# Steps of the deviation chain spread over the turn, the value bias moved, and the query distances placed ahead of the mixing products

## What was changed

The value bias is no longer added to V on VectorE; ScalarE copies V, and VectorE adds the bias, multiplied by the kernels' sum, to the right sides (`bvz`, `zv`). The deviation comes from `bn_aggr` per row, a first guess in one step and three refinements, as single steps placed between other steps of the turn. The query projection's low parts are placed between the parts of the right sides, and the norms, clamps and exponential products are reordered. In the lists of TensorE, ScalarE and VectorE the query distances and turned kernels stand ahead of the mixing products, or of the steps that go with them. In the output phase the deviation steps are spread between the copies of the hidden layer, and `add_bias` has one more wait. Cut to its core:

```diff
+        weights_loads += [(a["bvz"][h % hpc * slots:(h % hpc + 1) * slots, h // hpc, 0:DA],
+                           ins["bv"][:, h * DA:(h + 1) * DA].broadcast_to([slots, DA])) for h in range(HA)]
...
+            ve.tensor_scalar(a["bvz"][:, :, 0:DA], a["bvz"][:, :, 0:DA], t.reg[:, 1:2], None, ALU.mult)
...
-def inverse_deviation(ve, x, ST, RS, made, part, between=None):
...
+def rsqrt_steps(rows):
+    return rows + 12
+def inverse_deviation(ve, x, ST, RS, made, n):
+    rows = ST.shape[1]
+    y, neg, v, w = (RS[:, i, :] for i in range(4))
+    MV = RS[:, 4:6, :].rearrange("p a r -> p r a")
+    if n < rows:
+        ve.bn_aggr(MV[:, n, :], ST[:, n, :]).then_inc(made.sem, 1)
+        return
+    ve.wait_ge(made.sem, made.upto(x, n - 1))
+    if n == rows:
+        ve.tensor_scalar(v, MV[:, :, 1], EPS, None, ALU.add).then_inc(made.sem, 1)
+    elif n == rows + 1:
+        ve.tensor_scalar(y.bitcast(I32), v.bitcast(I32), -0.5, float(RSQRT_SEED), ALU.mult, ALU.add)\
+            .then_inc(made.sem, 1)
+    elif n == rows + 11:
+        ve.scalar_tensor_tensor(out=neg, in0=MV[:, :, 0], scalar=-1.0, in1=y, op0=ALU.mult, op1=ALU.mult)\
+            .then_inc(made.sem, 1)
+    elif (n - rows - 2) % 3 == 0:
+        ve.tensor_tensor(w, y, y, ALU.mult).then_inc(made.sem, 1)
+    elif (n - rows - 2) % 3 == 1:
+        ve.scalar_tensor_tensor(out=w, in0=w, scalar=-0.5, in1=v, op0=ALU.mult, op1=ALU.mult).then_inc(made.sem, 1)
+    else:
+        ve.scalar_tensor_tensor(out=y, in0=w, scalar=1.5, in1=y, op0=ALU.add, op1=ALU.mult).then_inc(made.sem, 1)
...
@@ -478,11 +476,13 @@
         PQ = sb("pq", [P, 2, CH, T])
         PN = sb("pn", [P, NT, CH * P])
         ZM = sb("zm", [P, CZ, hpc, R])
+        ZV = sb("zv", [P, CZ, R])
         Z = sb("z", [P, 2, CH, R])
         W = sb("w", [P, 2, CH, slots])
 
-        order = ([("kv", 0, 2), ("kv", 1, 2), ("q", 0, 2), ("den", 0, 2), ("num", 0, 2)]
-                 + [("cq", i, 5) for i in range(CH)] + [("t", i, 5) for i in range(NT * TB)]
+        mixing = [("den", 0, 2), ("num", 0, 2)]
+        queries = [("cq", i, 5) for i in range(CH)] + [("t", i, 5) for i in range(NT * TB)]
+        order = ([("kv", 0, 2), ("kv", 1, 2), ("q", 0, 2)] + (queries + mixing if solver else mixing + queries)
                  + [("xt", 0, 4), ("xt", 1, 4)] + [("z", i, 5) for i in range(ZB)]
                  + [("ak", 0, 4), ("ak", 1, 4), ("aq", 0, 4), ("aq", 1, 4), ("h", 0, 2)]
                  + [("v", i, 4) for i in range(NT)] + [("ck", i, 4) for i in range(CH)])
...
@@ -835,6 +836,14 @@
                             .then_inc(square_high[stage].sem, 1)
                 return step
 
+            def take_v(x):
+                for i in range(NT):
+                    act.wait_ge(ready["v"].sem, ready["v"].upto(x, i))
+                    if x.follows(2):
+                        act.wait_ge(ready["z"].sem, ready["z"].upto(x, back=2))
+                    act.activation(VA[:, x.par, i, :, 0:DA], ring.bank("v", i)[:, 0:M].rearrange("p (h d) -> p h d", h=HA),
+                                   ACT.Copy).then_inc(free["v"].sem, 1)
+
             def kernels_k(x):
                 for i in range(CH):
                     act.wait_ge(free["ck"].sem, free["ck"].upto(x, i))
@@ -862,12 +871,12 @@
                     act.wait_ge(b_low, len(pairs))
 
             if CH == 2:
-                pipeline(act, [(2, exp_k), (2, exp_q), (4, norm2), (5, kernels_k), (3, norm1), (4, take_xt),
-                               (5, kernels_q), (4, take("ak")), (4, take("aq")), (0, split_x), (0, high_weights)],
+                pipeline(act, [(2, exp_k), (2, exp_q), (5, kernels_k), (4, norm2), (5, kernels_q), (3, norm1),
+                               (4, take_xt), (4, take("ak")), (4, take("aq")), (0, split_x), (4, take_v), (0, high_weights)],
                          peel=8)
...
-            def stats(part):
-                def step(x):
-                    if part == 0:
+            def stats(x):
+                if not (isinstance(x.s, int) and x.s == N):
+                    ve.wait_ge(ready["h"].sem, ready["h"].upto(x))
+                    for i in range(2):
+                        ve.bn_stats(ST[:, i, :], ring.bank("h")[:, i * M:(i + 1) * M]).then_inc(stat1.sem, 1)
+
+            def deviation(n):
+                def step(x):
+                    if n == 0:
                         if not (isinstance(x.s, int) and x.s == N):
-                            ve.wait_ge(ready["h"].sem, ready["h"].upto(x))
-                            for i in range(2):
-                                ve.bn_stats(ST[:, i, :], ring.bank("h")[:, i * M:(i + 1) * M])\
-                                    .then_inc(stat1.sem, 1)
                             ve.wait_ge(stat1.sem, stat1.upto(x))
                         if x.follows(1):
                             ve.wait_ge(stat2.sem, stat2.upto(x, back=1))
@@ -993,8 +1004,9 @@
                             ve.wait_ge(free["h"].sem, free["h"].upto(x, back=1))
                         if x.follows(2):
                             ve.wait_ge(xn_made.sem, xn_made.upto(x, back=2))
-                    weave = solver and x.s + (3 if part == 2 else 2) >= 17
-                    inverse_deviation(ve, x, ST, RS, rs_made, part, weave and solver.every(2, ve, 0))
+                    if solver and n % 2 and x.s >= 14:
+                        solver.advance(1, ve, 0)
+                    inverse_deviation(ve, x, ST, RS, rs_made, n)
                 return step
 
             def solve_rest(x):
...
-            def take_v(i):
-                def step(x):
-                    ve.wait_ge(ready["v"].sem, ready["v"].upto(x, i))
-                    if x.follows(2):
-                        ve.wait_ge(ready["z"].sem, ready["z"].upto(x, back=2))
-                    ve.tensor_tensor(VA[:, x.par, i, :, 0:DA],
-                                     ring.bank("v", i)[:, 0:M].rearrange("p (h d) -> p h d", h=HA),
-                                     bv[:, :].rearrange("p (h d) -> p h d", h=HA), ALU.add).then_inc(free["v"].sem, 1)
-                return step
-
-            def clamp(stage):
+            def low(stage, i):
+                dst, bias, width, used = (KT, ba["k"], TL, "ck") if stage == "ak" else (QT, ba["q"], T, "cq")
+
+                def step(x):
+                    ve.wait_ge(high[stage].sem, high[stage].upto(x, i))
...
+            def landmark_norm(i):
+                def step(x):
+                    ve.wait_ge(ready["ck"].sem, ready["ck"].upto(x, i))
+                    ve.tensor_tensor_reduce(LD[:, i, :], ring.bank("ck", i)[:, T:TL], t.diag[:, :], 1.0, 0.0,
+                                            ALU.mult, ALU.add, LN[:, i:i + 1]).then_inc(ln_made.sem, 1)
+                return step
+
+            def clamp(stage, i):
                 width = TL if stage == "ck" else T
...
+            def right_sides(i, part):
+                def step(x):
+                    own = Z[:, x.par, i * CZ:(i + 1) * CZ, :]
+                    if part == 0:
+                        ve.wait_ge(ready["z"].sem, ready["z"].upto(x, i))
+                        if i:
+                            ve.wait_ge(zr_made.sem, zr_made.upto(x, i - 1))
+                        elif x.follows(1):
+                            ve.wait_ge(zr_made.sem, zr_made.upto(x, back=1))
+                        ve.tensor_tensor(ZM[:, :, :, :],
+                                         ring.bank("z", i)[:, 0:CZ * hpc * R].rearrange("p (c h r) -> p c h r", c=CZ, h=hpc),
+                                         t.bz[:, :, :].unsqueeze(1).broadcast_to([P, CZ, hpc, R]), ALU.mult)\
+                            .then_inc(free["z"].sem, 1)
+                    elif part == 1:
+                        ve.wait_ge(free["z"].sem, free["z"].upto(x, i))
+                        if x.follows(2):
+                            ve.wait_ge(z_stored[x.par], dma_count(x, back=2))
+                        ve.tensor_reduce(own, ZM[:, :, :, :].rearrange("p c h r -> p c r h"), AX_X, ALU.add)\
+                            .then_inc(zr_made.sem, 1)
+                    elif part == 2:
+                        ve.wait_ge(zr_made.sem, zr_made.upto(x, i))
+                        if i:
+                            ve.wait_ge(z_made.sem, z_made.upto(x, i - 1))
+                        elif x.follows(1):
+                            ve.wait_ge(z_made.sem, z_made.upto(x, back=1))
+                        ve.tensor_tensor(ZV[:, :, :], BVZ[:, i * CZ:(i + 1) * CZ, :],
+                                         own[:, :, DA:R].broadcast_to([P, CZ, R]), ALU.mult).then_inc(zv_made.sem, 1)
+                    else:
+                        ve.wait_ge(zv_made.sem, zv_made.upto(x, i))
+                        ve.scalar_tensor_tensor(out=own, in0=own, scalar=t.reg[:, 1:2], in1=ZV[:, :, :],
+                                                op0=ALU.mult, op1=ALU.add).then_inc(z_made.sem, 1)
+                return step
...
```

(148 more changed lines are left out.)

10 lines of the change are left out of this document (2 added, 8 removed).

## The program it belongs to

```python
ek = exp(k); num = einsum('ts,nsd->ntd', ew, ek * v); den = einsum('ts,nsd->ntd', ew, ek)   # mixing
h = (sigmoid(q) * num / den) @ out_w + out_b + flatten(x)
h = layernorm(h) * ln_g + ln_b
h = concatenate([h, txt])                                  # 384 tokens x 256
n = layernorm(h)
Q, K, V = n @ Wq.T + bq, n @ Wk.T + bk, n @ Wv.T + bv      # 16 heads of 16
C_Q = maximum(|Q|^2 + |landmarks|^2 - 2 Q.landmarks, 0)    # query distances
Phi_Q = exp(-C_Q / temperature)
Z = [Phi_K.T @ V, sum of Phi_K]                            # right sides of the systems
Y = solve(exp(-W / temperature) + 1e-6 * eye, Z)
h = h + (Phi_Q @ Y, divided by its last column) @ Wo.T + bo
h = h + ffn(layernorm(h))                                  # two layers, each with gated low-rank experts
```

## Baseline

| | |
|---|---|
| median of three runs | 1765.64 us (1763.42 to 1767.68) |
| profiled execution: its own time | 1764.64 us |
| profiled execution: span | 1761.7 us |
| TensorE matmul busy | 1633.5 us (93%) |
| TensorE weight loads busy (they overlap the matmuls) | 1589.2 us (90%) |
| VectorE busy | 1429.0 us (81%) |
| ScalarE busy | 811.3 us (46%) |
| GpSimd busy | 428.0 us (24%) |
| mean granted TensorE clock | 0.986 of full speed |

### Profiler output for the unedited kernel

The page is one execution under the profiler, slowest core; times in us unless marked ns, Lnnn a source line. Parts: engine busy times, 40 slices in busy tenths (PEclk is TensorE's granted clock), DMA queues, the critical chain, the costliest instruction groups (busy, mean ns, idle before and its releaser), DMA issues. The chain is left out here.

```text
span 1761.7 us, 34823 instructions
## 1 busy us (share of the span) xinstructions
PE 1633.5 (93%) x11116; PEld 1589.2 (90%) x11116; DVE 1429.0 (81%) x4553; ACT 811.3 (46%) x1584; POOL 428.0 (24%) x534
## 2 busy tenths in 40 slices
PE   1699999999999999998599999999999999999997
PEld 1599999999999999997599999999999999999997
DVE  2588888888889988987688889889888887777773
ACT  2466666667666666655233333333333333333331
POOL 1344344344344443443301101101011010110100
PEclk9999999999999999998699999999999999999998
DMA  4212122222122221211200101101111011010110
GB/s 125 81 55 69 45 60 67 73 64 58 46 67 73 64 67 44 78 32 42 74 29 29 55 29 64 55 27 55 46 39 55 27 55 57 28 55 28 54 37 20
DMA packets 73292, 93.79 MB, mean 53 GB/s; under 512 B 31822, under 2 KB 51344, under 8 KB 73200
## 3 DMA queue, kind: packets, MB, share of 16 engines
q1 hardware_dynamic: 71616, 91.05, 17.1%
q10 hardware_dynamic: 1584, 1.77, 0.4%
HBM read 53.41 MB, written 39.39 MB: 53 GB/s over the span
## 5 line engine op out<-in xcount | busy, mean ns | idle before, releaser
L409 PE MATMUL bank<-w,b_hid 128*128 128x284 f32 x2304 | 334.5, 299 | 9.3 <-DVE b_hid L1687 8.6
L409 PEld LDWEIGHTS bank<-w,b_hid 128*128 128x128 f32 x2304 | 311.8, 189 | 17.2 <-DVE b_hid L1687 15.3
L409 PE MATMUL bank<-b_xt,w 128*128 128x384 f32 x1536 | 316.8, 341 | 0.0
L409 PEld LDWEIGHTS bank<-b_xt,w 128*128 128x128 f32 x1536 | 267.2, 188 | 0.0
L1610 ACT ACTIVATE b_hid<-bank 128x384 fp32r<-128x384 f32 x256 | 126.0, 492 | 257.1 <-PE bank L1545 257.0
L1644 POOL TENSOR_TENSOR b_yy<-b_yl,bz 128x272 f32<-128x272 f32 x32 | 23.8, 744 | 687.5 <-DMA b_yl<-y_spill 687.5
L1687 DVE SCALAR_TENSOR_TENSOR b_hid<-bank,b_hid 128x384 fp32r<-128x384 f32 x256 | 133.7, 551 | 19.7 <-ACT b_hid L1610 18.8
L907 POOL TENSOR_TENSOR a_ks<-a_kw,a_ks 128x400 fp32r<-128x400 f32 x64 | 102.7, 1605 | 158.8 <-ACT a_ks L834 158.8
L662 PE MATMUL bank<-a_ew,a_ek 128*128 128x256 f32 x512 | 119.5, 387 | 14.6 <-ACT a_ek L785 14.6
L662 PEld LDWEIGHTS bank<-a_ew,a_ek 128*128 128x128 f32 x512 | 97.3, 195 | 28.1 <-ACT a_ek L785 15.3
L1061 DVE TENSOR_SCALAR a_ck<-bank,a_ln 128x384 f32<-128x384 f32 (+1 forms) x128 | 80.1, 626 | 43.2 <-PE bank L732 39.8
(11 more groups left out here) (221 smaller groups left out, 3913.8 us busy)
## 6 DMA issues: line engine op xcount, KB each, us to landing
a_x<-in_x SPq DMA_DIRECT2D x64, 256.0 KB, 3.9
h_spill<-a_h SPq DMA_DIRECT2D x32, 384.0 KB, 4.2
pq_spill<-a_pq SPq DMA_DIRECT2D x32, 384.0 KB, 4.2
b_pq<-pq_spill SPq DMA_DIRECT2D x32, 384.0 KB, 3.4
b_h<-h_spill SPq DMA_DIRECT2D x32, 384.0 KB, 3.8
out<-b_out SPq DMA_DIRECT2D x32, 384.0 KB, 2.5
a_h<-in_txt SPq DMA_DIRECT2D x32, 128.0 KB, 2.0
a_pk<-in_w SPq DMA_DIRECT2D x1, 568.0 KB, 3.6
```

The lines of the kernel that those rows point to most:

```text
L409: mm = pe.matmul(out, a, b, start=start and n == 0, stop=stop and n == len(passes) - 1)
```

## A guess before measuring

The prediction took TensorE to set the pace in the steady part of the systems phase, stopping once a turn at the first key distance. Its terms summed as 1765.6 - 4 - 3 - 3 + 2 = 1757.6, say 1758 us, within 1746 to 1771.

## Measured

Change in run time: -0.27%.

| | before | changed |
|---|---|---|
| median | 1765.95 us (12 runs) | 1761.22 us (12 runs) |
| ratio of the changed kernel to before | | 0.9973, 95% interval 0.9961 to 0.9985 |
| profiled execution: time, span | 1764.64 us, 1761.7 us | 1756.04 us, 1754.3 us |
| VectorE, ScalarE busy | 1429.0, 811.3 us | 1380.0, 836.3 us |
| mean granted TensorE clock | 0.986 | 0.993 |

A forecast was written before the change was run, and what follows sets the result against it.

The forecast's parts named there:

- The stop at the key distances: Steady turns of the systems phase: at most 0.3 us a turn comes back, counted as 0.15 us, about 4 us.
- The turned kernels would find their exponentials just in time: Steady turns, new order: exponentials at 422.3 us, turned kernels at 422.4 us; 2 us set for turns that miss it.
- The last turns: Turns without mixing: query distances wait for the clamps, 7.4 us in three stops; clamps coming earlier are worth about 3 us.
- The output phase: Stops on VectorE's hidden copies are 7.5 us; cutting the chain into pieces of three takes back 3 us.
- The sixteen bias loads: Small loads at the start of the kernel, counted as nothing.
- The strongest way to the other side: Turned kernels miss their exponentials by 0.6 us in some 28 turns, adding 17 us instead of 2; ends at 1774 us.

The follow-up runs named there:

- the kernel with mixing first: The changed kernel with the mixing products again ahead of the query distances and turned kernels on TensorE, ScalarE and VectorE; 1758.95 us, ratio 0.9966.

## Looking back

### Why the prediction was right, and which terms were not

The forecast was 1758 us, within 1746 to 1771; 1761.22 us was measured. The side and the range held, but several terms were wrong and cancelled, so that the closeness of the number is in part luck.

- *The stop at the key distances: at most 0.3 us a turn comes back, since the landmark products are ready just behind the query copies.* The mechanism was right. The stop fell from 0.78 to 0.52 us, with the landmark products as the new releaser. The size counted, 0.15 us or 4 us in all, was too small: 0.26 us a turn is 7 us. Of these, 5.6 us show in the turns once the next stop is taken away too (677.86 us for 28 turns before, 672.24 us then).
- *The turned kernels would find their exponentials just in time, 2 us for turns that miss them.* This is the step that failed most in the steady turns. The two times compared, 422.3 and 422.4 us, lay closer together than such an estimate can tell. Weight loads stood idle 0.35 us in nearly every turn. With the key kernels' exponentials one place earlier on ScalarE the steady turn went from 24.27 to 24.02 us, 6.9 us over 28 turns. So this term was 7 us and not 2, and took back the whole gain of the first: 28 turns take 1.2 us more than before.
- *The last turns: 3 us, because the clamps come earlier.* They gave 6.3 us. The stops at the query distances fell from 7.4 to 3.5 us, so the mechanism held. The clock was left out: before, the granted TensorE clock, which is 2.4 or 1.2 GHz, averaged 0.64 of 2.4 GHz from 805 to 810 us and 0.66 from 830 to 835 us, at the end of and behind stops of 3.39 and 3.68 us, and the matmuls then took 0.52 instead of 0.34 us. TensorE's timeline before:

```profile
807.66 1.30 PE L409 MATMUL bank<-a_qt,a_ll 128*128 128x384 f32 x3 [3.39 <-DVE a_ck L1061]
808.75 0.52 PE L731 MATMUL bank<-a_qs,a_bd 128*128 128x384 f32 x1
...
829.14 0.77 PE L409 MATMUL bank<-a_qt,a_ll 128*128 128x384 f32 x3 [3.68 <-DVE a_ck L1061]
...
830.88 0.52 PE L731 MATMUL bank<-a_qs,a_bd 128*128 128x384 f32 x1
```

  In the changed kernel, whose longest such stop is 1.56 us, the granted clock stayed at 1.00 there:

```profile
827.46 0.76 PE L406 MATMUL bank<-a_qt,a_ll 128*128 128x384 f32 x3 [1.56 <-DVE a_ck L1066]
```

  Putting the clamps late again in these turns alone brought back stops of 2.45 and 3.52 us, the 0.52 us matmuls, and 4.2 of the 6.3 us. The other 2.1 us were not isolated.
- *The output phase: 3 us, because a chain in pieces no longer holds up the hidden copies.* The size is close, the reason is wrong. The pieces did free the hidden copies, but they put the chain's last step as late as before, and TensorE then stood for the normalized tokens instead: 16.2 us of idle weight loads, after 15.0. With the same steps in two blocks these stops were gone and thirty samples took 13.7 us less. The chain's last step ends 5.98 us behind its statistics before (mean of samples 2 to 30), 6.13 us with the steps spread and 4.81 us with the blocks. What gains is the shorter chain: alone, in two blocks on the kernel before, it took 14.3 us from the thirty samples and 11.9 us from the total.
- *The sixteen bias loads count as nothing.* They delay the first key and value product, by 3.0 us in the profiled execution. ScalarE issued them one after another, ahead of the first copies that VectorE waits for. ScalarE's timeline before:

```profile
14.52 0.46 ACTq L212 DMA_DIRECT2D a_bv<-in_bv  x1
...
20.17 0.63 ACT L215 ACTIVATE a_attn_wq<-attn_wfq 128x512 fp32r<-128x512 f32 x1 [3.88 <-DMA a_bv<-in_bv]
```

  and in the changed kernel:

```profile
13.35 8.76 ACTq L214 DMA_DIRECT2D a_bvz<-in_bv  x16
...
23.81 0.63 ACT L217 ACTIVATE a_attn_wq<-attn_wfq 128x512 fp32r<-128x512 f32 x1 [0.39 <-DMA a_bvz<-in_bv]
```

  8.76 us for sixteen is 0.55 us each, for 1 KB, about what a load of 256 KB took to issue in the same list (0.39 to 0.57 us). ScalarE then waited only 0.39 us more for the last to land. The Trainium skill, page "DMA: Bandwidth & Descriptors", section "Issuing engines are not separate DMA queues", says that issuing from several engines saves only the sequencer's issue time, usually small beside the DMA itself. One issue was small here too, 0.55 us against a median landing of 2.8 us; sixteen in a row were not. With the sixteen moved to SyncE's queue, behind the token weights, they took 7.25 us to issue there, VectorE waited 3.30 us for them, and the first product still started at 39.04 us, against 36.70 us before. What the later start costs in the end is not shown: in eight profiles the stretch behind it, up to the first key distance, varies from 62.97 to 67.95 us.
- *The strongest way to the other side, the turned kernels missing their exponentials in each turn,* did happen, at about 0.25 us instead of 0.6 us a turn. (Its sum was off by a little: 17 us instead of 2 makes 1757.6 + 15 = 1772.6 us, not 1774.)

The main cause of the measured 4.7 us is the last three turns of the systems phase. They are 6.3 us shorter, because the clamps come earlier there, the stops fall and the clock stays up. Of this, 1.3 us is lost at the hand-over to the output phase, for a reason that was not isolated. The output phase adds a small remainder: 3.7 us over thirty samples in the profiled execution, 1.1 to 2.0 us in the profiles of the four kernels that kept the changed output phase, and 2.0 to 2.9 us in its first sample. (Of the thirty, the second sample of the phase makes the spread: there the granted clock was 1.2 GHz for 2.8 us in the changed kernel's profile and for 7.7 to 10.3 us in the four others.) Against it stand 1.2 us in the steady turns and the first product's start, 3 us later. The two larger gains that the change holds, about 7 us at the key distances and about 14 us from the shorter chain, are spent by where the change puts its work: the first on the new order, the second on the spreading.

The first output sample owes most of its gain to the extra wait of the bias addition. Before, GpSimd's bias addition of a later sample ran beside the first sample's chain, and one small step stood still with it (VectorE and GpSimd before):

```profile
873.55 1.80 POOL L1650 TENSOR_TENSOR b_h<-b_h,bo 128x768 f32<-128x768 f32 x1 [6.72 <-DMA b_h<-h_spill]
873.64 1.73 DVE L396 SCALAR_TENSOR_TENSOR b_rs<-b_rs 128x3 f32<-128x3 f32 x1
```

In the changed kernel the same addition waits for the normalized tokens:

```profile
874.26 1.81 POOL L1679 TENSOR_TENSOR b_h<-b_h,bo 128x768 f32<-128x768 f32 x1 [9.47 <-ACT b_xn L1646]
```

There the chain ends 2.78 us behind its statistics instead of 4.80 us, and TensorE's stop for the normalized tokens is 5.9 instead of 7.9 us. The shorter chain without the extra wait gives 4.42 and 7.5 us. The six kernels with the wait agree; no run takes the wait out alone.

### What to carry to other kernels

Splitting a dependent chain among other work frees the work behind it and delays whoever needs its last step; check both consumers before calling it a gain, and shorten the chain first. When a wait is taken away, look for the next releaser within some tenths of a microsecond, and read the weight loads' idle time and not only the matmuls'. Two times that an estimate puts 0.1 us apart are a risk of a wait in every turn, and should be priced over all turns.

### What the runs showed of the hardware

A small step of VectorE with both inputs in SBUF stood still while GpSimd worked on large SBUF operands. The output phase of the changed kernel, VectorE and GpSimd in one sample:

```profile
1329.01 0.16 DVE L395 SCALAR_TENSOR_TENSOR b_rs<-b_rs 128x3 f32<-128x3 f32 x1
...
1329.37 1.85 POOL L1679 TENSOR_TENSOR b_h<-b_h,bo 128x768 f32<-128x768 f32 x1 [1.64 <-DMA b_h<-h_spill]
...
1329.56 1.69 DVE L397 SCALAR_TENSOR_TENSOR b_rs<-b_rs 128x3 f32<-128x3 f32 x1
```

The step on 128x3 numbers, 0.16 us elsewhere, took 1.69 us and ended with GpSimd's addition. The same was seen in the sample looked at before the change (1.84 us beside 1.85 us) and with the blocks (1.76 us). It struck 26 of the 32 chains before, 27 in the changed kernel, 24 with the shorter chain alone and 19 with the blocks, and each time the step ended within 0.03 us of the addition. VectorE's hidden copies, with one input in PSUM, took 0.56 us on average beside these additions in the changed kernel, as they did elsewhere. So one step of most such chains cost ten others, and where it falls is part of the chain's length.

TensorE's granted clock fell to 1.2 GHz behind a stop of 2.45 us, with the clamps late in the last turns, but not at once: the first matmuls behind it still took 0.34 us, and the mean from 810 to 815 us is 0.77 of 2.4 GHz. Behind two nearby stops of 1.57 and 2.65 us in the last turns of the kernel with mixing first, it stayed at 1.00. No run isolates what decides between the two.
